# Second bias of a ternary feed-forward block added by GpSimd instead of by matmuls, and weight loads issued two rounds later

**Trace summary.** The page is one execution under the profiler, slowest core; times in us unless marked ns, Lnnn a source line. Parts: engine busy times, 40 slices in busy tenths (PEclk is TensorE's granted clock), DMA queues, the critical chain, the costliest instruction groups (busy, mean ns, idle before and its releaser), DMA issues.

```text
span 3071.7 us, 95309 instructions
## 1 busy us (share of the span) xinstructions
PE 2927.1 (95%) x34258; PEld 2561.2 (83%) x34258; DVE 2340.4 (76%) x6543; ACT 1745.9 (57%) x4596; POOL 1655.8 (54%) x1836
## 2 busy tenths in 40 slices
PE   6999989989999999998999989989999899999899
PEld 5888878878887888887888878878888788888788
DVE  6888777677777787877677777767777788777766
ACT  4777742267777224775777762257777422554345
POOL 7778830078886224334788851057888345227610
PEclk9999999999999999999999999999999999999999
DMA  4211121021111101000211121012111200100001
GB/s 141 71 45 45 45 82 31 24 62 43 42 39 39 44 20 43 12 11 26 64 42 39 39 87 32 24 32 69 41 40 44 62 21 7 28 1 1 1 15 41
DMA packets 178759, 122.62 MB, mean 40 GB/s; under 512 B 27532, under 2 KB 175336, under 8 KB 178024
## 3 DMA queue, kind: packets, MB, share of 16 engines
q1 hardware_dynamic: 177432, 117.77, 14.3%
q10 hardware_dynamic: 1104, 1.90, 0.2%
HBM read 48.29 MB, written 20.98 MB: 23 GB/s over the span
## 4 chain that ended last, share of the span: by engine, by line
PE 82%; DVE 7%; issue 4%; POOL 3%; DMA 1%; ACT 1%; SPq 1%; DVEq 0%; POOLq 0%; ACTq 0%
PE bank L377 7%; PE bank L379 7%; PE bank L378 7%; PE pair_bank L561 6%; PE scores L522 5%; PE scores L377 4%; PE scores L378 4%; PE scores L379 4%; PE bank L492 3%; PE pair_bank L377 2%; PE pair_bank L788 2%; PE pair_bank L787 2%; PE pair_bank L786 2%; PE scores L732 2%; PE scores L731 2%
## 5 line engine op out<-in xcount | busy, mean ns | idle before, releaser
L2736 POOL TENSOR_TENSOR prob<-prob,rsum 128x384 f32<-128x384 f32 x512 | 457.4, 922 | 254.6 <-DVE rsum L1925 254.6
L1261 ACT ACTIVATE prob<-prob,nmax 128x192 f32<-128x192 f32 x1024 | 452.1, 444 | 158.5 <-DVE nmax L1919 158.5
L1463 ACT ACTIVATE gate<-scores,bias 128x512 f32<-128x512 f32 x192 | 132.4, 690 | 511.9 <-PE scores L379 511.9
L2723 POOL TENSOR_TENSOR rn<-ss,mhalf 128x16 f32<-128x16 f32 x128 | 375.3, 2932 | 10.7
L2704 POOL TENSOR_TENSOR rstd<-meanvar,eps 128x4 f32<-128x4 f32 x48 | 11.0, 230 | 624.1 <-DVE meanvar L1850 624.1
L377 PE MATMUL bank<-wqkv_hi,hT_hi 128*128 128x512 f32 x768 | 335.1, 436 | 8.0 <-DVE hT_lo L1858 3.7
L2730 POOL TENSOR_TENSOR qk<-rot_t 128x512 f32<-128x512 f32 x256 | 322.6, 1280 | 19.4 <-DVE ss L1892 12.7
L1919 DVE CUSTOM_DVE_ANT_0 prob<-scores,masks,rn 128x192 f32<-128x192 f32 x768 | 267.5, 414 | 65.6 <-PE scores L522 65.2
L379 PE MATMUL bank<-wqkv_hi,hT_lo 128*128 128x512 f32 x768 | 305.2, 397 | 0.2 <-issue 0.2
L378 PE MATMUL bank<-wqkv_lo,hT_hi 128*128 128x512 f32 x768 | 303.1, 395 | 0.0
L1268 ACT ACTIVATE probT<-scores 128x384 f32<-128x384 f32 x512 | 225.3, 497 | 10.7 <-PE scores L540 10.7
(11 more groups left out here) (347 smaller groups left out, 9530.9 us busy)
## 6 DMA issues: line engine op xcount, KB each, us to landing
Vlo<-V SPq DMA_DIRECT2D x256, 64.0 KB, 2.0
Vhi<-V SPq DMA_DIRECT2D x256, 64.0 KB, 2.0
H<-Y SPq DMA_DIRECT2D x128, 64.0 KB, 1.8
H<-ya SPq DMA_DIRECT2D x128, 64.0 KB, 1.8
yb<-Y SPq DMA_DIRECT2D x128, 64.0 KB, 1.6
HB<-Y SPq DMA_DIRECT2D x32, 256.0 KB, 2.8
HB<-yb SPq DMA_DIRECT2D x32, 256.0 KB, 3.1
raw<-in_L_ffn_wqkv SPq DMA_DIRECT2D x4, 1536.0 KB
```

Of the source, the lines that this page charges most:

```text
L1261: e.activation(pb, pb, ACT.Exp, bias=nm[r][:, x:x + 1], scale=-1.0, accum_out=sums[r][:, x:x + 1]).then_inc(s_acEX[gi], 1)
L2723: e.tensor_tensor(rn[u][:, :], ss[u % 2][:, :], mhalf[:, :], ALU.pow).then_inc(s_plRN, 1)
L2736: e.tensor_tensor(pair, pair, rs[:, 2 * gi:2 * gi + 2].unsqueeze(2).to_broadcast([P, 2, KW]), ALU.mult).then_inc(s_plPN[gi], 1)
```

**Old kernel.**

- median of 3 runs: 3074.22 us (3072.13 to 3074.41)
- profiled execution, its own time: 3073.63 us
- span in the profile: 3071.7 us
- TensorE matmuls busy: 2927.1 us (95%)
- VectorE busy: 2340.4 us (76%)
- ScalarE busy: 1745.9 us (57%)
- GpSimd busy: 1655.8 us (54%)
- mean granted TensorE clock: 0.989
- chain that ended last, by engine: PE 82%, DVE 7%, issue 4%, POOL 3%

**Reference program.**

```python
x = x + 0.5 * _L0_ffn_ref(_layernorm(x), ...)   # twice: a small network of 2 layers,
                                                # each local attention (8 heads, window 128) + gated feed-forward
x = x + _L0_attn_ref(_layernorm(x), ...)        # between the two: linear attention
x = x + 0.5 * _L1_ffn_ref(_layernorm(x), ...)   # the ternary block, once before and once after:
x = x + _L1_attn_ref(_layernorm(x), ...)        # gated attention

def _L1_ffn_ref(x, W1, b1, W2, b2):
    Wq1 = _quantize(W1)                         # -1, 0 or 1
    Wq2 = _quantize(W2)
    h = relu(einsum('bsd,fd->bsf', x, Wq1) + b1)
    return einsum('bsf,df->bsd', h, Wq2) + b2   # b2: 256 values
```

**Modification.** The bias matmuls of the ternary passes and the rows and the constant tile that they read are gone; the first real matmul of each bank opens it. GpSimd halves b2 once and adds it to the four X tiles of each group after VectorE has normalized them; VectorE waits for that addition before it adds the product. In SyncE's attention pass two turns of the loop now come before the loads of the feed-forward weights.

```diff
 # TensorE, second product of a ternary pass
-                    if joined and c == 0 and isinstance(n, int) and n == 0:
-                        e.wait_ge(s_prepV, cnt['V'] + 5 + OFF)
-                        e.wait_ge(s_prepB, cnt['B'] + 2 + OFF)
...
-                            if opens:
-                                e.matmul(acc[u // 2][:, :], bone[:, :], brows[:, :], start=True, stop=False, skip_group_check=True)
-                            e.matmul(o, hidh[:, c % RING, lt], raw2_r[:, :, c * P:(c + 1) * P], start=False, stop=False, skip_group_check=True)
+                            e.matmul(o, hidh[:, c % RING, lt], raw2_r[:, :, c * P:(c + 1) * P], start=opens, stop=False, skip_group_check=True)
 # VectorE
+                            if u == u0:
+                                e.wait_ge(s_plXB, G - GRP * NRUN + 1 + OFF)
                             e.scalar_tensor_tensor(v, o, 0.5, v, ALU.mult, ALU.add).then_inc(s_dvYB, 1)
...
-                def bias_rows():
-                    two = brow[:, :].unsqueeze(1).to_broadcast([P, 2, D])
-                    pair = brows[:, :].rearrange('p (a c) -> p a c', a=2)
-                    e.wait_ge(s_small, cnt['small'] + OFF)
-                    e.tensor_copy(pair, two).then_inc(s_prepV, 1)
-                    e.wait_ge(s_prepV, cnt['V'] + 4 + OFF)
-                    e.tensor_tensor(pair[TAILG:P], two[TAILG:P], pair[TAILG:P].bitcast(F32), ALU.subtract).then_inc(s_prepV, 1)
 # GpSimd
+                def bias_added(n):
+                    e.wait_ge(s_dvXN, U * (G0 + n + 1) + OFF)
+                    e.wait_ge(s_prepB, cnt['B'] + 2 + OFF)
+                    x = X[:, bass.ds(U * n, U), :]
+                    e.tensor_tensor(x, x, brow[:, :].unsqueeze(1).to_broadcast([P, U, D]), ALU.add).then_inc(s_plXB, 1)
+
                 def group(n, last):
+                    if not l0:
+                        bias_added(n)
                     if not last and not (not l0 and isinstance(n, int) and n == 0):
                         ffn_stats(pas, l0, n + 1)
...
-                    e.memset(bone[:, :].bitcast(F32), 1.0 / TAILG).then_inc(s_prepB, 1)
                 group(0, False)
+                if ternary:
+                    e.wait_ge(s_small, cnt['small'] + OFF)
+                    e.tensor_scalar(brow[:, :], brow[:, :], 0.5, None, ALU.mult).then_inc(s_prepB, 1)
 # SyncE, attention pass
+                with e.Fori(0, 2) as i:
+                    iteration(i + 1)
                 weights_rounded()
                 loads()
-                with e.Fori(0, NIT - 2 if run else GRP - 3) as i:
-                    iteration(i + 1)
+                with e.Fori(0, NIT - 4 if run else GRP - 5) as i:
+                    iteration(i + 3)
```

More of the change, by code:

```diff
@@ L154, in build @@
         zrow = HB[0:B, 0, 0:P]
-        bone = sb("bias_one", [P, P], F32R)
         Vleft = [[sb(f"V{n}{i}", [P, INNER]) for n in ("lo", "hi")] for i in range(2)]
@@ L186, in build @@
         w1_h, w1_l = sb("w1_hi", [P, KD, (2 * CH - 1) * P], F32R), sb("w1_lo", [P, KD, (2 * CH - 1) * P], F32R)
-        brows = sb("bias_rows", [P, 2 * D], F32R)
+        sb("bias_rows", [P, 2 * D])
         w2_h = sb("w2_hi", [P, CF, D], F32R)
@@ L331, in build @@
         g_peU, g_acXN, g_plO, g_dvU = sem("g_peU"), sem("g_acXN"), sem("g_plO"), sem("g_dvU")
-        g_plBO = sem("g_plBO")
+        g_plBO, s_plXB = sem("g_plBO"), sem("s_plXB")
         everything = [s_prepV, *s_x, s_raw, s_lndvST, s_lndvAG, s_lnplRV, s_lndvXN, s_lnsST, s_prepA, s_prepB, s_small, s_raw2,
@@ L343, in build @@
                       g_acK, g_peKK, g_dvC, g_peQ, g_acQ, g_peO, g_dvS2, g_dvA2, g_acO, g_plR2, g_peU, g_acXN, g_plO,
-                      g_dvU, g_plBO]
+                      g_dvU, g_plBO, s_plXB]
         def spare(run, T):
@@ L703, in loads_F @@
                 prep['P'] += 1 + CF
-                prep['V'] += 5
+                prep['V'] += 3
                 prep['B'] += 2 + 2 * CF
@@ L2232, in gated_group @@
                             follow(c)
-                    if ternary and first:
-                        bias_rows()
                 def relu_group(n, par, pending=None, c0=0, c1=CF):
```

**After the run.** Change in run time: -0.49%.

The changed kernel took 3058.60 us (median of 6 runs, 3054.01 to 3061.09) against 3074.04 us before (6 runs, 3070.16 to 3076.29): the ratio is 0.9951, 95% interval 0.9939 to 0.9963, so 15 us are gained. I had forecast 3063 us.

The account below looks back on a forecast made before the run. The prediction took TensorE to bound both feed-forward passes of the second block (195.13 of 200 us busy). Sum: 3074 - 7 (bias matmuls) - 5 (moved loads) + 1 (disturbed VectorE) = 3063 us, range 3056 to 3071 us.

Parts of the forecast that it names:

- 32 bias matmuls are worth 0.235 us each, 7 us in all: Ternary feed-forward passes: 32 x 0.235 = 7.5 us of TensorE time removed, counted as 7 us since the last stretch is less full.
- 7 - 1 = 6 us: Ternary passes: 7 us gained from removed bias matmuls, less 1 us in the sum for VectorE work disturbed by GpSimd.
- The moved loads give 5 us of at most 12: Four attention passes: issuing the weight loads two rounds later removes part of 1.8 to 3.6 us of stall per pass.
- "part" of the idle time: After the loads in each attention pass: only part of 1.8 to 3.6 us, four times, should vanish, counted as 5 us.
- entering the loop while the queues are full of weights: Attention loop's first turn: 2 MB of loads fall there, read as causing TensorE's 3.6 us and GpSimd's 4.8 us waits.
- GpSimd's additions take 2.6 us each and cost 0 to 2 us: Ternary passes: 16 additions of 128x1024, 41 us in all on a GpSimd idle over half the time; VectorE disturbed 0 to 2 us.
- The way to the other side: Stall of 3 to 4 us moves with the loads or grows, additions slow VectorE 0.4 us or more a group: 3076 us.

**Why the prediction was right, and which term was too small.**

**TensorE bounds the ternary passes, and 32 bias matmuls are worth 0.235 us each, 7 us in all: right within the noise.** With the bias change alone the kernel took 3066.81 us against 3073.99 us, ratio 0.9978 (0.9969 to 0.9987): 7 us, with 4 to 10 us in the interval. That is net of what GpSimd's additions cost; the forecast had 7 - 1 = 6 us for the two together. The price had to be read from the chain of waits, where such a matmul takes 0.23 to 0.24 us. By their recorded 0.39 us it would have been 12.5 us.

**The moved loads give 5 us of at most 12: the direction was right, this term was too small, and it is the one that made 3063 us out of 3059.** It is also the main cause of the gain: with the loads moved alone the kernel took 3064.17 us against 3073.99 us, ratio 0.9970 (0.9960 to 0.9981), 9 us. Two things had been left out. I counted only "part" of the idle time as lost to the loads, while nearly all of it was: in the four stretches of 20 us after the loads TensorE missed 10.2 us before, and after the change 1.5 us there and 1.5 us at the new places, where 0.1 us had been missed before. That is 10.2 - 1.5 - (1.5 - 0.1) = 7.3 us. And the longer idle times cost more than their length: in the last pass the granted clock fell to 0.83 over the 10 us from 2078.5 us, the lower level (1.2 GHz) for part of it, and matmuls took 0.42 us instead of 0.28. At the new places the clock stays at 1.00. The Trainium skill, "Advanced Engine Details and Errata", section Clock Domains, says that the array is gated to 1.2 GHz when idle; this trace agrees, with those 0.42 us behind 3.56 us without a matmul.

**The stall comes from entering the loop while the queues are full of weights: the weights were right, the entry was not, and a second kind of wait stands beside it.** The prediction put the loads into the loop's first turn. They fell ahead of it: in the fourth pass TensorE stood still from 2077.24 to 2080.80 us, on the last tile that is written out before the loop, and began the loop at 2090.46 us. In the second and the fourth pass TensorE stood still for 2.5 and 3.6 us in front of a matmul for which it had nothing to wait. With only the nine small loads moved, SyncE issued the transfers of V 7.5 us after the first load instead of 11.0 us, and these stalls stayed (2.8 and 3.0 us) with the time (ratio 0.9995, 0.9986 to 1.0004). With only the two large loads moved (2 MB) the whole gain came (ratio 0.9965, 0.9952 to 0.9979). With all of them moved one turn instead of two, so that they met the first turn of the loop, idle times of 1.65 and 1.88 us came back in the same two passes (in the fourth on the last tile of that turn), the kernel gained 6 to 7 us instead of 9 (ratio 0.9976, 0.9967 to 0.9985), and none came at two turns, where the queues that carry instructions move almost nothing. What the runs show is that 2 MB of weights hurt while those queues still bring code and not after. That the code itself comes late is what I conclude from it, and it is not shown: no view shows a packet of instructions beside the engine that waits for it. The Trainium skill, "Runtime: NRT & Kernel Launch", section Instruction fetch mechanics, says that each sequencer fetches its code by a DMA queue of its own in blocks of 16 KiB, and that the cost is mostly hidden. This trace agrees in part: one of its two instruction queues moved 137 packets with 2.24 MB in the kernel before, 16 KiB each, the other 86 with 0.70 MB, half that size, and more than these two queues it does not show. If the conclusion above holds, the cost was not hidden in these two passes, where 2.5 and 3.6 us were lost beside 2 MB of other traffic. The second kind, in the first and the third pass, is a wait of 1.7 and 2.2 us for the halves of V, which lie behind eleven loads in SyncE's queue. It is gone when either the nine small or the two large loads are moved, so it takes both, and how much each adds stays open. It shrinks to 0.4 and 0.7 us at the new place, though SyncE issues loads for 8.1 and 7.7 us there (9.3 and 9.6 us at the old one). Why it is shorter there was not tried.

**GpSimd's additions take 2.6 us each and cost 0 to 2 us by disturbing VectorE: the durations were near, and the cost is there, at the upper end.** They took 2.39 us. VectorE was disturbed more than I thought, by 27 us of busy time in one kind of subtraction (last section), and little of it reached TensorE: it waited 1.5 us for an operand that VectorE delivered late beside the first two additions, a wait that no kernel with the bias matmuls has, and 4.5 us instead of 3.7 for the normalized X. That makes some 2 us. The kernel with the bias change alone shows the same, 1.4 us and 4.1 us.

**The way to the other side, in which the stall moves along with the loads, did not come about.** At the new places it would have shown as 3 to 4 us a pass; TensorE misses 1.5 us in all four together.

The main cause of the 15 us is thus the place of the 2 MB of weights (9 us with the loads moved alone), and the bias matmuls that are gone give the rest (7 us alone).

**What to carry to other kernels.**

As far as this kernel shows, a block of weights that is needed late should not be loaded while the engines run code for the first time: in front of a loop and in its first turn. Look for idle time of TensorE with "issue" as its releaser inside a row of matmuls without a wait, beside a high DMA share (0.44 to 0.54 in the 20 us stretches with such a stall here), and move the load behind it. Price a matmul that is to be removed by what it takes on the chain of waits, and look whether the granted clock fell behind a stall: it did behind those of 2.5 and 3.6 us, and not behind those of 1.65 and 1.88 us.

**What the runs showed of the hardware that was not expected.**

GpSimd's additions disturbed VectorE strongly, at little cost. The subtraction hid_lo = hid - hid_hi, by form, in the ternary passes of before and of after (busy us, mean ns, then idle time and what ended it):

```profile
L2187 DVE TENSOR_TENSOR hid_lo<-hid,hid_hi 128x512 fp32r<-128x512 f32 x127 | 90.3, 712 | 56.2 <-ACT hid_hi L1470 54.0
```

```profile
L2181 DVE TENSOR_TENSOR hid_lo<-hid,hid_hi 128x512 fp32r<-128x512 f32 x127 | 117.6, 936 | 25.7 <-ACT hid_hi L1464 23.6
```

It reads two operands from SBUF, and its busy time grew by 27.3 us, while its idle time shrank by 30.5 us. The median of one stayed at 693 ns. Least, median and most of one, before and after:

```profile
L2187 DVE TENSOR_TENSOR hid_lo<-hid,hid_hi x125: 657/693/2728, 2613.6 to 3059.2; 128x512 fp32r<-128x512 f32 x125
```

```profile
L2181 DVE TENSOR_TENSOR hid_lo<-hid,hid_hi x127: 661/693/2895, 2603.6 to 3045.5; 128x512 fp32r<-128x512 f32 x127
```

So the longest one says little, but there are more of them: in the timeline one subtraction took over 2.5 us before, beside another GpSimd operation, and 15 did after, 14 of them beside one of the 16 additions (2388 ns). VectorE's additions of a PSUM bank to X, with one operand in SBUF, kept their 0.415 us. This agrees with the Trainium skill, "SBUF — State Buffer", section "SBUF: two separate sides", by which a VectorE operation with two SBUF inputs and a GpSimd operation hold the ports they share one after the other and not at once.
